# First half's attention masks on VectorE, leftover work spread over the steps, five steps held back

**Profiler page.** How to read it: one execution, slowest core, us unless ns; L and a number is a source line. 1 busy time by engine, 2 the same in 40 slices (tenths; PEclk the granted TensorE clock), 3 DMA queues, 4 the chain that set the end, 5 groups by cost and what they waited for, 6 DMA issues and landing times.

```text
span 399.8 us, 6426 instructions; the slowest of 8 cores (396.7 to 399.8 us)
## 1 busy us (share of the span) xinstructions
PE 363.4 (91%) x2518; PEld 259.7 (65%) x2518; DVE 215.6 (54%) x438; ACT 205.1 (51%) x362; POOL 125.6 (31%) x152
## 2 busy tenths in 40 slices
PE   7786976999999989989999999989988997899995
PEld 7445544667788877755556557889843443489994
DVE  3368296657886676266343225474479881153321
ACT  2272754274555556525445555546602778754552
POOL 4233561000100054735213215565601000046563
PEclk9999999899999999999999999999989999999999
DMA  7995000003200002800000000003600000000000
GB/s 149 291 297 165 0 2 0 0 0 48 25 0 2 0 0 61 167 11 2 3 1 2 3 0 0 2 2 118 121 0 3 3 5 3 2 2 13 2 2 13
DMA packets 14057, 15.16 MB, mean 38 GB/s; under 512 B 1510, under 2 KB 11158, under 8 KB 13782
## 3 DMA queue, kind: packets, MB, share of 16 engines
q1 hardware_dynamic: 13596, 14.29, 14.3%
q10 hardware_dynamic: 432, 0.47, 0.6%
HBM read 12.08 MB, written 2.67 MB: 37 GB/s over the span
## 4 chain that ended last, share of the span: by engine, by line
PE 58%; DVE 10%; ACT 8%; issue 4%; POOL 3%; DMA 3%; SPq 1%; POOLq 0%; DVEq 0%
PE ps L786 9%; PE ps L787 8%; PE ps L788 8%; PE ps L823 5%; PE ps L825 4%; PE ps L824 4%; PE ps L984 4%; PE ps L900 3%; DVE negp L1484 3%; PE ps L952 3%; PE ps L912 2%; PE ps L960 2%; ACT h_hi L1166 2%; DMA q_all<-qd 2%; PE ps L675 2%
## 5 line engine op out<-in xcount | busy, mean ns | idle before, releaser
L662 POOL TENSOR_TENSOR h_lo<-hid,h_hi 128x512 fp32r<-128x512 f32 x64 | 82.2, 1287 | 152.8 <-ACT h_hi L1166 152.7
L1160 ACT ACTIVATE sg<-ps 128x512 f32<-128x512 f32 x88 | 52.5, 598 | 88.3 <-PE ps L788 87.9
L786 PE MATMUL ps<-xn_hi,w_hi 128*128 128x512 f32 (+1 forms) x256 | 92.0, 359 | 1.9 <-DVE hid L1427 0.9
L1427 DVE TENSOR_TENSOR hid<-sg,ps 128x512 f32<-128x512 f32 x88 | 60.1, 683 | 52.4 <-PE ps L788 51.3
L787 PE MATMUL ps<-xn_lo,w_hi 128*128 128x512 f32 (+1 forms) x256 | 86.9, 339 | 0.0
L788 PE MATMUL ps<-xn_hi,w_lo 128*128 128x512 f32 (+1 forms) x256 | 86.6, 338 | 0.0
L1166 ACT CAST h_hi<-hid 128x512 fp32r<-128x512 f32 x96 | 58.9, 613 | 9.8 <-DVE hid L1427 9.1
L1240 ACT ACTIVATE pr<-ps 128x512 f32<-128x512 f32 x80 | 44.7, 597 | 29.7 <-PE ps L960 22.1
L786 PEld LDWEIGHTS ps<-xn_hi,w_hi 128*128 128x128 f32 x256 | 48.5, 190 | 12.4 <-issue 3.0
L788 PEld LDWEIGHTS ps<-xn_hi,w_lo 128*128 128x128 f32 x256 | 48.6, 190 | 5.5
L787 PEld LDWEIGHTS ps<-xn_lo,w_hi 128*128 128x128 f32 x256 | 48.7, 190 | 5.0 <-issue 0.7
(11 more groups left out here) (164 smaller groups left out, 426.9 us busy)
## 6 DMA issues: line engine op xcount, KB each, us to landing
w_raw<-in_Wg SPq DMA_DIRECT2D x4, 512.0 KB, 10.6
w_raw<-in_Wu SPq DMA_DIRECT2D x4, 512.0 KB, 8.4
w_raw<-in_Wd SPq DMA_DIRECT2D x4, 512.0 KB, 10.7
k_all<-kd SPq DMA_DIRECT2D x4, 256.0 KB, 4.5
kd<-k_part SPq DMA_DIRECT2D x2, 384.0 KB, 3.1
q_all<-qd SPq DMA_DIRECT2D x4, 192.0 KB, 6.4
x<-in_hidden SPq DMA_DIRECT2D x2, 256.0 KB, 5.2
rinv<-in_rinv SPq DMA_DIRECT2D x1, 512.0 KB, 11.4
```

What stands on the lines that cost most here:

```text
L662: g.tensor_tensor(h_lo[:, k % H_BUFS, :], hid[:, k % 4, :], h_hi[:, k % H_BUFS, :].bitcast(F32), ALU.subtract).then_inc(f["hlo"], 1)
L786: pe.matmul(dst[:, at], w_hi[m][:, w], x_hi[:, tok], start=True, stop=False)
L1160: a.activation(sg[:, k % 2, :], gate_bank(k), ACT.Silu).then_inc(f["gated"], 1)
L1427: v.tensor_tensor(hid[:, k % 4, :], sg[:, k % 2, :], up_bank(k), ALU.mult).then_inc(f["prod"], 1)
```

**Starting point.**

| what | value |
|---|---|
| median of 3 runs | 401.81 us (401.13 to 402.65) |
| the profiled execution's own time | 401.63 us |
| its span on the slowest core | 399.8 us |
| busy, PE / DVE / ACT / POOL | 363.4 / 215.6 / 205.1 / 125.6 us |
| shares of the chain that ended last | PE 58%, DVE 10%, ACT 8%, POOL 3%, DMA 3% |
| PE's waits for POOL's `h_lo`, 250 to 375 us | 1.3 us, 2 times |
| PE's wait for DVE's `ntok`, 250 to 375 us | 0.8 us, once |
| DVE's addition into `a0T` (L1374) at 58.84 us | 1.71 us |

**Computes.**

```python
x = x + attn_a(layernorm(x))   # conv, pooled attention (cumulative means), GELU block
x = x + ffn(layernorm(x))      # 8 experts: sum of (silu(h @ Wg) * (h @ Wu)) @ Wd
x = x + attn_b(layernorm(x))   # 16 heads of width 8, causal, slope * (key - query) added
x = x + ffn(layernorm(x))      # the same weights again
# x: (4, 1024, 128) f32; W: 8 x 128 x 512
```

**Patch.** In the first half VectorE applies the masks: the reduction for the maxima becomes one that adds a mask as it reads, and the scores are capped (minimum with a constant) into SBUF, from where ScalarE takes the exponential in place. The scores from item 10 on go in pairs through two banks, and values and results move one or two places. Five steps are held back instead of four. The leftover operations of the first sub-layer get about one place a step, the last quarter's weight splits are spread by halves, and the second tile's normalisation moves from steps 12 to 15 to steps 22 to 25. The links of the second projection stand closer, its own-token selection has an entry of its own, and VectorE takes the low part of steps 66 and 67 from GpSimd.

```diff
-HELD = 4
+HELD = 5
-FIRST_POOL_LOW = CH
+VECTOR_LOW = tuple(range(CH)) + (FIRST_STEP[TILES] + 2, FIRST_STEP[TILES] + 3)
-LEFT = {"T9": 1, "stats9": 1, "norm9": 2, "T10": 3, "h3": 3, "up": (4, 4, 5, 5), "hid1": (4, 4, 5, 5), "gelu": 6,
-        "down": (8, 8, 9, 9), "y": 9, "T13": 10, "x1": 10}
-LOW_AT = (4, 5, 6, 7, 8, 9, 14, 17, 18, 19, 20, 21)
+LEFT = {"meank": 0, "vq": 1, "a2": 2, "T9": 4, "stats9": 5, "norm9": 8, "T10": 9, "h3": 9, "up": (10, 11, 12, 13),
+        "hid1": (10, 11, 12, 13), "gelu": 14, "down": (16, 16, 17, 17), "y": 17, "T13": 18, "x1": 18}
+LOW_AT = (3, 4, 6, 7, 8, 9, 14, 15, 16, 19, 20, 21)
+HIGH_AT = (3, 4, 5, 6, 9, 10)
...
+S_PAIRED = 10
-SCORES_ALONE = len(max_items(1)) // 2 - ALONE // 2 + 5
+SCORES_ALONE = len(max_items(1)) // 2 - ALONE // 2 + 4
...
-    put(PER * 12, 0, "fstats", 1)
-    put(PER * 13 + 1, 0, "fnorm", 1)
-    put(PER * 15, 0, "fT", 1)
+    for c, k in enumerate(HIGH_AT):
+        put(PER * k + 2, 0, "w_high", (3, c // 2, c % 2))
+    put(PER * 24, 0, "o_zeros", 0)
+    put(PER * 22, 0, "fstats", 1)
+    put(PER * 23 + 1, 0, "fnorm", 1)
+    put(PER * 25, 0, "fT", 1)
...
-        todo += [(first + k, 2, "scores", (n * per + k,)) for k in range(per)]
-        todo += [(first + k + VALUES_LATER, 3, "values", (n * per + k) // 2) for k in range(1, per, 2)]
-        done = first + per - 1 + VALUES_LATER
-        todo += [(done + 1, 4, "o_out", n), (done + 2, 5, "oT", n)]
+        for k in range(per):
+            i = n * per + k
+            if i < S_PAIRED:
+                todo.append((first + k, 2, "scores", (i,)))
+            elif i % 2 == 0:
+                todo.append((first + k, 2, "scores", (i, i + 1)))
+        later = [VALUES_LATER if n * per + k < S_PAIRED else VALUES_PAIRED for k in range(per)]
+        todo += [(first + k + later[k], 3, "values", (n * per + k) // 2) for k in range(1, per, 2)]
+        done = first + per - 1 + later[-1]
+        todo += [(done, 4, "o_out", n), (done + 1, 5, "oT", n)]
...
-PROJ_AT_2 = ((2, "yout"), (4, "yT"), (4, "stats"), (7, "norm"), (12, "xT"), (14, "q"), (15, "k"),
-             (16, "rest"), (17, "second"), (20, "v"))
-MAXIMA_AT, MT_LATER, SCORES_LATER, VALUES_LATER = 34, 4, 8, 1
+PROJ_AT_2 = ((2, "yout"), (3, "yT"), (3, "stats"), (5, "own"), (7, "norm"), (10, "xT"), (12, "q"), (13, "k"),
+             (14, "rest"), (14, "second"), (18, "v"))
+MAXIMA_AT, MT_LATER, SCORES_LATER, VALUES_LATER, VALUES_PAIRED = 34, 4, 9, 2, 1
-CHAIN_AT, ALONE_AT = (3, 7, 8, 12, 14), 33
-CHAIN_HELD = (0, 0, 3, 6)
+CHAIN_AT, ALONE_AT = (3, 7, 8, 12, 14), 30
+CHAIN_HELD = (0, 0, 3, 9)
...
             def project(name, t):                          # TensorE
-                        pe.wait_ge(T["reduced"], M_EARLY)
+                        pe.wait_ge(T["capped"], S_EARLY)
...
             def maxima(items):                             # TensorE
-                    ends, last_part = j + blocks == extent(slot), p + 1 == len(work[0][1])
+                    ends, last_part = u > 0 and j + blocks == extent(slot), p + 1 == len(work[0][1])
             def scores(items):                             # TensorE
+                if i == S_PAIRED:
+                    pe.wait_ge(T["reduced"], M_EARLY)
...
-                    pe.wait_ge(T["exp"], i if i < S_EARLY else last + 1 - len(S_BANKS))
+                    pe.wait_ge(T["capped"], i)
...
-                    masked, last_part = j // HALVES >= u * SPT, p + 1 == len(work[0][1])
+                    masked, last_part = u > 0 and j // HALVES >= u * SPT, p + 1 == len(work[0][1])
...
+                    if k == FIRST_STEP[TILES]:
+                        down(k - 1)
...
-                    if k > k0:
+                    if k > k0 and k != FIRST_STEP[TILES]:
                         down(k - 1)
...
                 if name == "scores":                       # ScalarE
                     for it in i:
-                        act.wait_ge(T["scores"], it + 1)
-                        a.activation(pr_of(it), s_bank(it), ACT.Exp).then_inc(T["exp"], 1)
+                        if it < S_EARLY:
+                            act.wait_ge(T["capped"], it + 1)
+                            a.activation(pr_of(it), pr_of(it), ACT.Exp).then_inc(T["exp"], 1)
+                        else:
+                            act.wait_ge(T["scores"], it + 1)
+                            a.activation(pr_of(it), s_bank(it), ACT.Exp).then_inc(T["exp"], 1)
...
             x_high(0)
-            high_part(3)
...
-            step("meank", 1)
...
             def reduce(i):                                 # VectorE
+                if u == 0:
+                    for p, (slot, hp, _, blocks) in enumerate(parts):
+                        width = blocks * P
+                        ins = v.tensor_tensor_reduce(
+                            m_bank(i)[:, p * width:(p + 1) * width], m_bank(i)[:, p * width:(p + 1) * width],
+                            mask_v[:, 2 * HALVES * P - width:], -1.0, -NEG, ALU.add, ALU.min,
+                            accum_out=to[:, e, hp, slot:slot + 1])
+                    ins.then_inc(T["reduced"], 1)
+                    return
...
+            def cap_scores(i):
+                n, k = S_ITEMS[i]
+                if i == 0:
+                    dve.wait_ge(s["own_loaded"], 7 * 16)
+                dve.wait_ge(T["scores"], i + 1)
+                v.tensor_tensor(pr_of(i), s_bank(i), cap[:, k // 2, :], ALU.min).then_inc(T["capped"], 1)
...
-                if run == 0:
-                    step("vq", 1)
-                    step("a2", 1)
-                    v.memset(bank(O_BANK), 0.0).then_inc(T["o_zeros"], 1)
```

More of the change, by code:

```diff
@@ L209, in schedule @@
         split = (g + 1) * per - ALONE // 2
-        first = max(split + SCORES_LATER_2, free)
-        assert g or first == SCORES_ALONE
+        first = max(split + SCORES_LATER_2, free) if g else SCORES_ALONE
         free = first + per
@@ L217, in schedule @@
                      (first + k + VALUES_LATER_2, 3, "values", i + k)]
-        todo += [(split, 1, "split", n), (split + MT_LATER_2, 1, "mT", n)]
+        todo += [(split, 1, "split", n), (split + (MT_LATER_2 if g else 1), 1, "mT", n)]
         if g + 1 < NG:
@@ L239 @@
 CHAIN = [(("cT", u), ("cproj", u), ("fstats", TILES + u), ("fnorm", TILES + u), ("fT", TILES + u)) for u in range(TILES)]
-PROJ_AT = ((2, "yout"), (4, "yT"), (4, "stats"), (8, "norm"), (13, "xT"), (15, "q"), (16, "k"),
+PROJ_AT = ((2, "yout"), (4, "yT"), (4, "stats"), (5, "own"), (8, "norm"), (13, "xT"), (15, "q"), (16, "k"),
            (17, "rest"), (18, "second"), (21, "v"))
-PROJ_AT_2 = ((2, "yout"), (4, "yT"), (4, "stats"), (7, "norm"), (12, "xT"), (14, "q"), (15, "k"),
-             (16, "rest"), (17, "second"), (20, "v"))
-MAXIMA_AT, MT_LATER, SCORES_LATER, VALUES_LATER = 34, 4, 8, 1
+PROJ_AT_2 = ((2, "yout"), (3, "yT"), (3, "stats"), (5, "own"), (7, "norm"), (10, "xT"), (12, "q"), (13, "k"),
+             (14, "rest"), (14, "second"), (18, "v"))
+MAXIMA_AT, MT_LATER, SCORES_LATER, VALUES_LATER, VALUES_PAIRED = 34, 4, 9, 2, 1
 MT_LATER_2, SCORES_LATER_2, VALUES_LATER_2 = 2, 5, 1
-CHAIN_AT, ALONE_AT = (3, 7, 8, 12, 14), 33
-CHAIN_HELD = (0, 0, 3, 6)
+CHAIN_AT, ALONE_AT = (3, 7, 8, 12, 14), 30
+CHAIN_HELD = (0, 0, 3, 9)
 WARM_FIRST = (20, 5, 8, 13, 8, 4)
@@ L280, in build @@
         ident_h = sb("ident_h", [P, 2, P], BF16)
+        mask_v = sb("mask_v", [P, 2 * HALVES * P], BF16)
+        cap = sb("cap", [P, HALVES + 1, NT], BF16)
         mask_h = sb("mask_h", [P, 2, HALVES, P], BF16)
@@ L372, in build @@
         f = {n: sem(f"ff_{n}") for n in
-             "st mv rs norm xT xhi xlo gate up tanh gated prod hhi hlo dn y_done y_part y_out yT xadd".split()}
+             "st mv rs norm xT xhi xlo gate up tanh gated prod hhi hlo_vector hlo_pool dn y_done y_part y_out yT xadd".split()}
         G = {n: sem(f"proj_{n}") for n in
@@ L379, in build @@
         T = {n: sem(f"att_{n}") for n in
-             """al_loaded ones o_zeros scores exp pv o_out oT onorm ctx job reduced combined m_split mT m_out
+             """al_loaded ones o_zeros scores capped exp pv o_out oT onorm ctx job reduced combined m_split mT m_out
              m_stored cT c_out proj xadd""".split()}
@@ L414, in s_bank @@
                 return bank((M_BANKS + S_BANKS)[(i - S_LAST) % (len(M_BANKS) + len(S_BANKS))])
+            if S_PAIRED <= i < S_EARLY:
+                return bank(BESIDE_BANKS[i % 2])
             return bank(S_BANK if i < S_EARLY else S_BANKS[i % len(S_BANKS)])
@@ L455, in _ @@
             sp.dma_start(mask_h[:], ap["mask_h"]).then_inc(s["own_loaded"], 16)
+            sp.dma_start(mask_v[:], ap["mask_v"]).then_inc(s["own_loaded"], 16)
+            sp.dma_start(cap[:], ap["cap"]).then_inc(s["own_loaded"], 16)
             sp.wait_ge(s["a_x1"], 2)
@@ L659, in _ @@
                 for k in range(k0, k1):
-                    if k >= FIRST_POOL_LOW:
+                    if k not in VECTOR_LOW:
                         pool.wait_ge(f["hhi"], k + 1)
```

(48 more changed lines are left out.)

**Effect.** The edit saved 3.0% of the run time.

The changed kernel takes 390.03 us in the median of 6 runs (389.03 to 392.94). Its ratio to the kernel before is 0.9703, 95% interval 0.9652 to 0.9754: faster by about 12 us. The profiled execution's own time is 390.31 us, its span on the slowest core 388.5 us.

The account below looks back on a forecast made before the run. TensorE was taken to bound the kernel nearly everywhere (91% of the span). From 401.8 us, 9 for the masks, 4 for the start and 1 for the tail gave 387.8, say 388 us, between 382 and 395.

Parts of the forecast that it names:

- the main cause: First half's attention: TensorE bounds 58.9 of 60 us, so masks taken off it come off the end; 9 us net.
- The mask term: First half's attention: score masks 7.0 us and maxima masks up to 7.0 leave TensorE, together 10.5 to 14 us; 9 net.
- new waits: First half's attention: crowded steps and exponentials that now wait for VectorE cost 3 us.
- One cost was put at nothing: VectorE in the first half's attention: it gains 24 caps of some 0.69 us, 16.6 us; no extra for masked reductions.
- three caps and a product that fall into one step: First half's attention: these and TANH's second operation share a step, exponentials wait for VectorE; 3 us of new waits.
- the 14 forecast: Whole kernel: gains of 9 us from masks, 4 from the start and 1 from the tail, taken off 401.8 us.
- The start: Start: leftover operations at one a step shorten TensorE's waits for the second block's residual and normalised tokens; 4 us.
- 3.5 us of TensorE's waits: At the start: TensorE's waits for the second block's residual, beside 2.3 us for its normalised tokens.
- The tail: Fifth held step, VectorE's two differences, closer links attack waits for GpSimd's difference (1.3 us) and last normalisation (0.8); 1 us.
- The forecast's way to a slower kernel: First half's attention: 24 caps stretched to 1.71 us give VectorE 65 us; ends near 408 us; chance of slower 0.04.

**Why the prediction came out right, and where its steps did not.**

The forecast was 388 us, between 382 and 395; measured were 390.0. The direction and the main cause were right, but it was luck that the sum came so near, as terms that were missing from it cancelled.

**The main cause.** The gain comes from the first half's masks leaving TensorE. With every score item alone, masks on TensorE against masks on VectorE is 397.81 against 387.03 us (with the kernel before at 401.71 and 402.67 us beside them), and steps 32 to 64, beside which the first half's attention runs, take 114.1 against 104.1 us: 10.0 us net. These lengths run from VectorE's product of one step to that of the other, as the median over the eight cores of one trace; the table has them in us:

| steps 32 to 64 | no pairs | pairs |
|---|---|---|
| masks on TensorE | 114.1 | 109.7 |
| masks on VectorE | 104.1 | 107.0 and 107.3 (the change, two traces) |
| kernel before | 116.2 | |

Either measure alone shortens the stretch, the masks' move by 10.0 us and the pairs by 4.4; both together shorten it by 6.8 to 7.1, so the pairs of the change take back part of what the masks gain. Where the pairs stay, the masks' move is worth only 2.4 to 2.7 us in the stretch, and in the time (393.10 us with masks on TensorE, 391.08 on VectorE) the intervals overlap.

**The mask term, 10.5 to 14 us off TensorE less 3 us of new waits.** Right in both parts where nothing is paired. From step 32 to step 58 TensorE's busy time falls from 98.6 to 85.9 us (length less idle time, mean over the cores), 12.7 us, and its idle time from step 48 to step 58 rises from 0.3 to 3.2 us. For the change as a whole only the net was right, by luck: 9 us were forecast for the stretch and 9.2 came (116.2 to 107.0). One cost was put at nothing: VectorE got the caps, but its masked reductions also took 21.8 us where the plain ones had taken 15.9.

**The step that failed: the pairs were given neither a gain nor a price.** The forecast laid the new waits to three caps and a product that fall into one step, and said nothing of the pairing of scores from item 10 on. In fact the pairs cost 3 us in this stretch (104.1 to 107.0) and 4 us in the whole: with these items alone again, and their values and results one place later, the kernel took 387.03 us against 391.08 on the same chip. Which of the two helps was not tried apart. With masks on TensorE the same pairs gain 4.4 us (114.1 to 109.7), since the two halves of the array work at once and four mask matmuls take 0.12 us where two alone took 0.11. The Trainium skill, "TensorE: Matmul & The Clock Gate", "Part 3: Packing small matmuls — row/col tiling", says that small matmuls at different tile positions run concurrently in the same array; the trace agrees, with these 0.12 us.

With masks on VectorE the pair's matmuls are shorter still, but two caps (1.28 us) and two exponentials (1.23 us) then stand in a row in two in-order queues, and the transposes of finished results waited 2.4 and 2.1 us for copies behind them. With no masks at all but the same pairs the idle time was 0.75 us from step 48 to step 58, so it takes VectorE's masks and pairs together. With the result's copy put ahead of the exponentials the 2.4 us wait went and the other, 1.8 us, stayed. The Trainium skill, "TensorEngine Tiling (Array Packing)", "PSUM Bottleneck", warns that tiling speeds up TensorE and not the emptying of PSUM; the trace agrees, as on a core at full clock the pairs took 3.7 us off TensorE's busy time from step 48 to step 58 (45.8 to 42.2 us) and its idle time rose by 3.8 (3.2 to 6.9).

So the waits cancel what the pairs save there and are not yet the loss: at full clock these steps took 49.1 us with pairs and 49.0 without. Half of the 3 us is the clock, told next (50.5 us in the median core). Another 1.1 us lie between steps 58 and 64 (14.5 us with pairs, 13.4 without), where TensorE waits 0.8 us for normalised tokens, with masks on TensorE too. The 2 us by which 10.0 less 3 falls short of 9.2 were gained by the rest of the change, which was not taken apart: with masks on TensorE and no pairs the stretch took 114.1 us, 2.1 less than before.

**The clock was not in the forecast for this stretch.** On the slowest core of the changed kernel, after TensorE had been busy 2.89 of 5 and 2.47 of 4 us, its granted clock went to 1.2 of 2.4 GHz (window, length, busy PE, PEld, DVE, ACT, POOL; PEclk, DMA share, GB/s):

```profile
207.00:212.00 5.00, 2.89 (x22) 1.38 (x21) 2.75 (x7) 2.84 (x7) 0.62 (x2) 1.00 0.01 2
...
215.00:219.00 4.00, 2.47 (x27) 1.16 (x25) 2.58 (x4) 2.36 (x6) 1.27 (x1) 1.00 0.01 4
219.00:226.00 7.00, 6.17 (x23) 3.23 (x23) 3.00 (x6) 3.11 (x6) 1.28 (x1) 0.51 0.00 0
```

Seven of the eight cores lost it for 3.4 to 6.8 us between steps 48 and 58 of the changed kernel, five of them already at the first of these two gaps; none did in the kernels without pairs or with masks on TensorE at the usual clock. One core had the same two gaps (2.1 and 2.4 us) and kept it; its window from step 48 to step 58:

```profile
178.40:227.50 49.10, 42.16 (x312) 22.07 (x311) 36.50 (x83) 29.29 (x55) 15.05 (x22) 1.00 0.01 2
```

These steps took 49.1 us at full clock, 50.5 where 3.4 us were at half of it and 51.8 where 6.8 were; without pairs they took 49.0 us on every core. The core that kept the clock ended at 381.7 us, the slowest at 388.5, and the slowest sets the time. Only 2.6 us of that difference lie in these steps: the slowest core had half the clock for 6.8 us more, from 277 to 284 us, in the second half's attention. In the median core the three stretches of the trace (start, first half's attention, rest) shrink by 13.7 us, close to the 14 forecast; the time shrank by about 12.

**The start, 4 us forecast.** Right in kind, too large: step 32 came 2.2 to 3.0 us earlier (135.9 us after VectorE's first statistics before; 132.9 to 133.7 in six traces with the new start). From step 0 to step 4 TensorE's idle time fell by 3.0 us (4.46 to 1.42) and the dip of the clock before step 12 went, but steps 4 to 32 idle 1.3 us more (0.92 to 2.22). The forecast also misread one wait. It counted 3.5 us of TensorE's waits as being for the second token block's residual, but 2.1 us of them are for the first block's, ahead of the steps, and stayed; only 1.4 us were for the second's. Both in the trace before:

```profile
32.64 1.32 PE L675 MATMUL ps<-ident,a0T 128*128 128x128 f32 x8 [2.10 <-DVE a0T L1374]
...
60.60 0.66 PE L675 MATMUL ps<-ident,a0T 128*128 128x128 f32 x4 [1.44 <-DVE a0T L1374]
```

**The tail, 1 us forecast for holding back a fifth step, two differences moved from GpSimd to VectorE and the closer links of the second projection.** It came to 1.5 us (134.1 to 132.6 after step 64), but not for the reason given. No run shows a gain by the fifth held step: with four held steps the part took 132.3 us and the kernel 388.72 (391.08 with five, intervals overlapping). TensorE's waits for GpSimd's difference (1.3 to 0.8 us) and the last normalisation (0.8 to 0.7) hardly moved. The gain lies between steps 74 and 80 (74.2 to 72.8 us) and is there with four held steps too (72.6); with the first half's masks on TensorE these steps took 73.3 and 73.7. Which of the remaining edits makes the gain was not tried.

**The forecast's way to a slower kernel** was caps that stretch to 1.71 us each, as one addition of the kernel before had. They took 0.685 us in the mean.

**What to carry to other kernels.**

Work that leaves the bounding engine is worth its start-to-start time there less the waits that its new home creates; the first could be read from the rows beforehand, the second was an estimate. But here packing the producer's work (pairs) paid only while the producer was the bound: once the masks had gone to VectorE, the same pairs that gained 4.4 us cost 3. After each move test the older or accompanying measures one at a time, and follow the in-order queues of all engines that share a place: a short copy that TensorE needed stood behind two exponentials, and moving it ahead removed that wait of 2.4 us, though no gain in time was shown. Look at the clock as well as at the waits: the waits only took back what the pairs had saved from step 48 to step 58, and the clock made the loss there.

**What the runs showed of the hardware.**

- A reduction that applies a mask as it reads (add, then minimum, with the result taken from the accumulator) took 708 ns for 512 columns and 141 ns more for reading the accumulator, against 686 ns for the plain reduction; split in two halves of 256 it took twice 453 and 141 ns.
- An exponential of 512 columns took 631 ns from SBUF and 596 ns from PSUM (page after).
- All eight cores of the changed kernel had two gaps of TensorE, of 2.1 and 2.2 to 2.4 us, 10 to 12 us apart. Five had half the clock for 3.4 us from about the end of the first gap on, two for 6.8 us from shortly before the end of the second, and one kept the full clock; no wait shows this loss.
